# Causal attention and ternary feed-forward: one bank of maxima per step copied by ScalarE, banks from a table, chunks normalised inside the attention loop, feed-forward unrolled to eight tiles

**Profiler page.** How to read it: one execution, slowest core, us unless ns; L and a number is a source line. 1 busy time by engine, 2 the same in 40 slices (tenths; PEclk the granted TensorE clock), 3 DMA queues, 4 the chain that set the end, 5 groups by cost and what they waited for, 6 DMA issues and landing times. The chain is left out here.

```text
span 2431.6 us, 40685 instructions
## 1 busy us (share of the span) xinstructions
PE 2338.7 (96%) x15360; PEld 1403.5 (58%) x15360; DVE 1759.6 (72%) x4155; ACT 1437.3 (59%) x2830; POOL 176.6 (7%) x245
## 2 busy tenths in 40 slices
PE   5999999999999999999999999999899999799997
PEld 3544544455445445555544555454588887588886
DVE  6889888888889887888878888895335543444543
ACT  3466666677777777777767777779523332332331
POOL 1110000111000101100010210001000000000000
PEclk7899999999999999999999999999899999899999
DMA  4000001100000200000020100205400000400000
GB/s 130 18 18 18 19 18 32 42 18 19 19 13 7 51 23 19 19 19 18 1 53 19 25 12 19 70 1 191 141 1 9 9 1 9 151 1 9 9 1 18
DMA packets 43289, 77.19 MB, mean 32 GB/s; under 512 B 10448, under 2 KB 20688, under 8 KB 41680
## 3 DMA queue, kind: packets, MB, share of 16 engines
q1 hardware_dynamic: 37344, 54.60, 8.3%
q0 software_dynamic: 5744, 19.92, 2.5%
HBM read 36.73 MB, written 4.19 MB: 17 GB/s over the span
## 5 line engine op out<-in xcount | busy, mean ns | idle before, releaser
L530 ACT ACTIVATE PR<-bank 128x512 f32<-128x512 f32 (+3 forms) x2304 | 1108.6, 569 | 334.1 <-PE bank L773 332.0
L598 DVE TENSOR_REDUCE pm<-bank 128x1 f32<-128x512 f32 x1792 | 1118.0, 683 | 195.0 <-PE bank L748 187.0
L787 PE MATMUL bank<-PR,V 128*17 128x512 f32 (+3 forms) x4608 | 561.1, 564 | 2.0 <-ACT PR L530 1.2
L1125 PE MATMUL bank<-e_hid,e_h_sb 128*128 128x512 f32 x2048 | 478.1, 395 | 0.0
L768 PE MATMUL bank<-MR,ones 64*128 64x512 f32 (+3 forms) x2304 | 455.6, 387 | 2.7 <-ACT MR L521 0.7
L1125 PEld LDWEIGHTS bank<-e_hid,e_h_sb 128*128 128x128 f32 x2048 | 384.8, 188 | 92.0
L952 ACT ACTIVATE e_tmp<-bank,e_s_sb 128x512 f32<-128x512 f32 x128 | 88.3, 690 | 342.5 <-PE bank L1125 341.9
L768 PEld LDWEIGHTS bank<-MR,ones 64*128 64x128 f32 x2304 | 228.2, 185 | 76.8 <-ACT PR L530 32.1
L748 PE MATMUL bank<-KA,QX 64*128 64x512 f32 (+2 forms) x992 | 252.6, 451 | 8.4 <-DVE pm L598 2.2
L1070 DVE CAST e_hid<-e_tmp 128x512 fp32r<-128x512 f32 x128 | 54.5, 426 | 267.7 <-ACT e_tmp L952 267.7
L748 PEld LDWEIGHTS bank<-KA,QX 64*128 64x128 f32 x992 | 125.7, 183 | 207.5 <-DVE pm L598 124.2
(11 more groups left out here) (97 smaller groups left out, 1627.6 us busy)
## 6 DMA issues: line engine op xcount, KB each, us to landing
e_h_sb<-in_h_dram POOLq DMA_DIRECT2D x4, 4096.0 KB, 20.8
xnT<-in_h_dram SPq DMA_DIRECT2D x8, 1024.0 KB, 6.1
KA<-qk_hi SPq DMA_DIRECT2D x96, 64.0 KB, 2.2
KA<-qk_lo SPq DMA_DIRECT2D x96, 64.0 KB, 2.2
QX<-qk_hi SPq DMA_DIRECT2D x80, 64.0 KB, 2.2
QX<-qk_lo SPq DMA_DIRECT2D x80, 64.0 KB, 2.3
xres<-in_x_dram SPq DMA_DIRECT2D x8, 512.0 KB, 7.3
out_dram<-e_y SPq DMA_DIRECT2D x8, 512.0 KB, 2.9
```

The costliest lines, as they stand in the source:

```text
L530: act.activation(PR[:, s % NPB, h, off:QB], ring_bank("score", s, h)[:, off:QB], ACT.Exp).then_inc(exp_done, 1)
L598: dve.reduce_max(pm[:, B % 2, i, a, p, 2 + c:3 + c], bank[:, :], AX.X).then_inc(mx_done, 1)
L787: last = pe.matmul(ACC[32 * h:32 * h + VW, off:QB], V[:, v_tile(B, t), GH * (B // NJ % 2) + h, :], PR[:, s % NPB, h, off:QB], start=(t == ...
L1125: last = pe.matmul(RING[(4 + n) % NR][:, :], w[:, c, P * o:P * (o + 1)], hid[:, (T + layer) % 2, part, c, :], start=(c == 0 and part == 0) ...
```

**Timings so far.**

| | before |
|---|---|
| time, median of 3 runs (lowest to highest) | 2429.91 us (2429.7 to 2430.32) |
| the profiled execution: time / span | 2433.38 us / 2431.6 us |
| PE busy | 2338.7 us, 96% |
| VectorE (DVE) busy | 1759.6 us, 72% |
| ScalarE (ACT) busy | 1437.3 us, 59% |
| GpSimd (POOL) busy | 176.6 us, 7% |

**Reference program.**

```python
# x: (1, 4096, 256) fp32, 16 heads of 16
xn = (x - mu) * rsqrt(var + LN_EPS) * gamma + beta
q, k, v = split(einsum('bne,fe->bnf', xn, w_qkv), 3)     # to heads, q scaled by d ** -0.5
sim = where(causal_mask, neg, einsum('bhqd,bhkd->bhqk', q, k))
out = einsum('bhqk,bhkd->bhqd', softmax(sim), v)
x = layernorm(x + out)
h = silu(x @ w1.T * s1) * (x @ w2.T * s2)                # 256 -> 1024, ternary weights
h = gelu(h @ h1.T * h1s); h = gelu(h @ h2.T * h2s)       # 1024 -> 1024
x = layernorm(x + h @ w3.T * s3)                         # 1024 -> 256
```

**Modification.** Four parts. (1) In `Schedule`, a bank use no longer takes bank `n % NRING` but the one that a small table-making model expects to be free first. The first unit after `av` in a step, if it is not on the diagonal, is "relayed": ScalarE copies its bank 0 to one of three SBUF buffers and VectorE reduces the copy, after it has reduced bank 1. (2) On diagonal banks one masked maximum over the whole width, written in place in PSUM, stands for a reduce plus a masked reduce over the last 128 columns. (3) Only chunks 0 and 1 are normalised ahead of the first step, by VectorE; chunks 2 to 7 are normalised by GpSimd and transposed between the steps, each some steps ahead of its projection. (4) The feed-forward is one straight program of eight tiles, with no loop and no clearing; the last tile's four row groups are normalised and stored one by one.

```diff
+LENGTHS = {"qk": (1900, 1100), "v": (1900, 500), "maxT": (600, 500), "acc": (600, 400)}
+DEVIATIONS = ((0, 1), (1, 2), (2, NJ))
+INTRO_QK = 2
+SCALE_LEAD, NORM_LEAD = 4, 2
...
+            if B < NJ:
+                for stage, lead in (("scale", SCALE_LEAD), ("norm", NORM_LEAD)):
+                    if (stage, B) != ("scale", 2):
+                        after.setdefault(max(0, s - lead), []).append((stage, B))
...
+        self.relay, after = {}, False
+        for op in self.ops:
+            if op[0] == "score":
+                after = False
+            if op[0] == "av":
+                after = True
+            if op[0] == "unit" and after:
+                after = False
+                if maxima_of(op[1])[op[2]][1] < op[1] % NJ:
+                    self.relay[op[1:]] = len(self.relay)
...
+        def take(use):
+            nonlocal now
+            n = min(range(NRING), key=lambda n: back[n])
+            now = max(now, back[n] + 105)
+            bank[use], former[use], holder[n], back[n] = n, holder[n], use, math.inf
+            return n
...
-        for c in range(NJ):
-            ops.append(("stat", c))
-            if c > 0:
-                ops += [("inverse", c - 1), ("scale", c - 1), ("norm", c - 1)]
-            if c in (1, 5):
-                ops.append(("qk", c // 4))
-        ops += [("inverse", NJ - 1), ("scale", NJ - 1), ("norm", NJ - 1), ("qk", 2), ("v", 0)]
+        ops += [("stat", 0), ("inverse", 0), ("scale", 0), ("norm", 0), ("qk", 0)]
+        ops += [("stat", 1), ("inverse", 1), ("scale", 1), ("norm", 1), ("qk", 1), ("v", 0)]
+        ops += [("stat", c) for c in range(2, NJ)] + [("inverse", 2), ("scale", 2)]
...
-        self.bank = {use: n % NRING for n, use in enumerate(uses)}
-        self.former = dict(zip(uses, [None] * NRING + uses))
+        self.bank, self.former = self.take_banks()
...
             def split(B):
...
+            def normalise(c):
+                pool.wait_ge(rstd_done, 3)
+                pool.wait_ge(xnt_ready, EC * c)
+                for i in range(TI):
+                    pool.tensor_scalar(xn[:, i, :], xres[:, TI * c + i, :], mv[:, c, i, 0:1],
+                                       rstd[:, c, i, :], ALU.subtract, ALU.mult).then_inc(xn_done, 1)
...
+            def relay(B, n):
+                k = PLAN.relay[B, n]
+                act.wait_ge(mx_ready, 2 * PLAN.index[B, n] + 1)
+                if k >= NRB:
+                    act.wait_ge(mx_done, mx_count(*relays[k - NRB], 0))
+                act.activation(mx_sb[:, k % NRB, :], ring_bank("unit", B, n, 0)[:, :], ACT.Copy).then_inc(mx_copied, 1)
...
             def maximum(B, n):
...
-                for a in range(2):
+                for a in PLAN.heads(B, n):
+                    if PLAN.relayed(B, n, a):
+                        k = PLAN.relay[B, n]
+                        dve.wait_ge(mx_copied, k + 1)
+                        dve.reduce_max(pm[:, B % 2, i, a, p, 1 + c:2 + c], mx_sb[:, k % NRB, :], AX.X).then_inc(mx_done, 1)
+                        continue
...
-                    before = own_before(B, i, p)
-                    if before:
-                        dve.wait_ge(mx_done, mx_count(*before, a))
-                    if i > 0:
-                        dve.reduce_max(pm[:, B % 2, i, a, p, 1:2], bank[:, 0:P * i], AX.X)
-                    dve.tensor_tensor_reduce(out=masked[:, p, a, :], in0=bank[:, P * i:P * (i + 1)], in1=below[:, :],
-                                             scale=1.0, scalar=-3.0e38, op0=ALU.add, op1=ALU.max,
+                    own = bank[:, 0:P * (i + 1)]
+                    dve.tensor_tensor_reduce(out=own, in0=own, in1=below[:, QB - P * (i + 1):QB], scale=1.0,
+                                             scalar=-3.0e38, op0=ALU.add, op1=ALU.max,
                                              accum_out=pm[:, B % 2, i, a, p, 0:1]).then_inc(mx_done, 1)
...
-        NB = 4
+        NB = NJ
...
-        with nc.Fori(0, NJ // NB) as b:
-            with ExitStack() as ctx_b:
-                program(b)
-            clear(nc, sems)
+        with ExitStack() as ctx_b:
+            program()
```

More of the change, by code:

```diff
@@ L1 @@
+import math
 import concourse.bass as bass
@@ L38 @@
 NRING = 7
+NRB = 3
 MAX_AHEAD = 3
 STACK_AHEAD = 8.0
-INTRO_QK = 3
+LENGTHS = {"qk": (1900, 1100), "v": (1900, 500), "maxT": (600, 500), "acc": (600, 400)}
+DEVIATIONS = ((0, 1), (1, 2), (2, NJ))
+INTRO_QK = 2
+SCALE_LEAD, NORM_LEAD = 4, 2
 def tiles_of(B):
@@ L118, in __init__, with relays @@
                      ("out", NB - 1)]
+        self.relays()
         self.count()
+    def relays(self):
+        self.relay, after = {}, False
[8 more added lines that the diff above has]
+                    self.relay[op[1:]] = len(self.relay)
+        self.mx, done = {}, 0
+        for item in self.items:
+            for a in self.heads(*item):
+                done += 1
+                self.mx[item + (a,)] = done
@@ new lines, in relayed, with heads, take_banks, by_scalar @@
+    def relayed(self, B, n, a):
+        return a == 0 and (B, n) in self.relay
+    def heads(self, B, n):
+        return (1, 0) if (B, n) in self.relay else (0, 1)
+    def take_banks(self):
+        now, act, dve, ended = 0.0, 0.0, 0.0, {}
+        back, holder = [0.0] * NRING, [None] * NRING
+        bank, former = {}, {}
+        def take(use):
[4 more added lines that the diff above has]
+            return n
+        def by_scalar(n, ready, length):
+            nonlocal act
+            act = max(act, ready) + length
+            back[n] = act + 180
+        for op in self.ops:
+            if op[0] == "score":
+                width = (QB - offset(*STEPS[op[1]])) / QB
+                taken = [take(("score", op[1], 2 * op[2] + a)) for a in range(2)]
+                now += 462 * width
+                for n in taken:
+                    by_scalar(n, now + 195, 50 + 427 * width)
+                ended[op[1]] = act + 180
+            if op[0] == "unit":
+                B, n = op[1:]
+                i, c, p = maxima_of(B)[n]
+                width = max_width(B, i, c) / QB
+                taken = [take(("unit", B, n, a)) for a in range(2)]
+                now += 231 * width
+                for a in self.heads(B, n):
+                    b = taken[a]
+                    if self.relayed(B, n, a):
+                        by_scalar(b, now + 195, 477)
+                        dve += 597
+                    else:
+                        dve = max(dve, now + 195) + 64 + 533 * width + (100 if c == B % NJ else 0)
+                        back[b] = dve + 137
+            if op[0] == "av":
+                width = (QB - offset(*STEPS[op[1]])) / QB
+                now = max(now, ended[op[1]]) + 854 * width + 290
+            if op[0] == "norm":
+                for f in range(EC):
+                    n = take(("norm", op[1], f))
+                    now += 440
+                    by_scalar(n, now + 195, 730)
+            if op[0] in LENGTHS:
+                n = take(op)
+                now += LENGTHS[op[0]][0]
+                by_scalar(n, now + 195, LENGTHS[op[0]][1])
+        return bank, former
@@ L235, in attend @@
         xnT = sb("xnT", [P, EC, S])
+        xn = sb("xn", [P, TI, E])
         KA = sb("KA", [P, NKA, 2, QB], fp32r)
@@ L247, in attend @@
         acc_sb = sb("acc_sb", [P, QB])
-        pm = sb("pm", [P, 2, TI, 2, 2, NJ + 1])
+        mx_sb = sb("mx_sb", [P, NRB, QB])
+        pm = sb("pm", [P, 2, TI, 2, 2, NJ])
         rowmax = sb("rowmax", [P, NX, TI, 2, 2])
         mneg = sb("mneg", [P, TI, P], fp32r)
-        below = sb("below", [P, P])
-        masked = sb("masked", [P, 2, 2, P])
+        below = sb("below", [P, QB])
         sums = sb("sums", [P, TI, GH, VW])
@@ L263, in attend @@
         low_max = sb("low_max", [P, 1], int32)
-        xn = PR[:, NPB - 1, :, :].rearrange("p h q -> p (h q)").rearrange("p (s i e) -> p s i e", s=2, i=TI)
         chunks = [xnT[:, 0, WC * slot:WC * (slot + 1)].bitcast(int32) for slot in range(2)]
-        low_row = masked[0:1, 0, 0, :]
+        low_row = below[0:1, 0:P]
         ored = xnT[:, 1, 0:WC].bitcast(int32)
@@ L295, in attend @@
         rowmax_done = sem("rowmax_done")
+        mx_copied = sem("mx_copied")
         mneg_hi = sem("mneg_hi")
@@ L344, in mx_count @@
         def mx_count(B, n, a):
-            return 2 * PLAN.index[B, n] + a + 1
+            return PLAN.mx[B, n, a]
         def stack_count(B):
             return 8 * 16 * (B + 1)
+        relays = list(PLAN.relay)
         CUTS = [0]
@@ L473, in _ @@
                     split(op[1])
+                if op[0] == "scale" and op[1] > 1:
+                    normalise(op[1])
                 if op[0] == "out":
@@ L487, in _, with deviation @@
         def _(act):
-            def deviation(c):
-                act.wait_ge(stat_done, 2 * TI * (c + 1))
-                act.activation(std[:, c, :, :], mv[:, c, :, 1:2], ACT.Sqrt, bias=eps[:, :]).then_inc(std_done, 1)
+            def deviation(n):
```

(112 more changed lines are left out.)

10 lines of the change are left out of this document (3 added, 7 removed).

**Predicted.** The prediction took TensorE, tied to VectorE in the attention, as the bound. Gains of 45 + 25 + 3 + 12 = 85 us gave 2345 us, between 2290 and 2395 us.

**Outcome.** Run time went down by 2.5%.

| | before | after |
|---|---|---|
| time, median | 2430.11 us (2429.7 to 2432.12, 4 runs) | 2368.08 us (2367.58 to 2370.69, 4 runs) |
| ratio of the times | | 0.9745, 95% interval 0.9728 to 0.9762 |
| profiled execution: span | 2431.6 us | 2369.0 us |

What follows compares the result with a forecast made beforehand.

Steps and rivals of the forecast that it cites:

- The seam and the tail: Feed-forward and end: the seam goes entirely, 22 us plus some 3 us of clock recovery; the tail gives about 3 us.
- ScalarE's copies as an earlier release of a bank and not as relief for VectorE: Attention steps: VectorE still reduces all 512 columns, only the bank comes free earlier; costs ScalarE about 0.5 us a copy.
- 0.08 us a step over 576 steps: Attention steps: 45 us gained from ScalarE's copies, the table of banks and the single masked maximum together.
- this floor: Attention steps with a copy: three engines are filled for 2.6 of 2.7 us, so the gain is bounded.
- The earlier first score: Start: six of eight chunks leave, first score perhaps 20 us earlier; their work returns inside the steps, 12 us net.
- The way to the other side: Attention: copies delay exponents, value products wait 0.2 us in 576 steps, 115 us lost, 2505 us; chance of slower 0.05.

**Why the prediction was right, and which sizes were off.**

The direction, the range and the two causes were right; two terms of the sum were too large. The forecast was 2345 us and the kernel took 2368.1 us, 62 us less than before. By removal from the changed kernel, the 62 us come from two parts of nearly equal weight: the feed-forward without a loop, and the PSUM banks that ScalarE's copies free early. With the feed-forward put back to two passes of four tiles the kernel took 2395.9 us, 27 us more. With ScalarE's copies taken out it took 2396.6 us, also 27 us more. Banks in strict rotation cost 5.6 us (the intervals just overlap) and diagonal banks reduced in two parts 2.7 us (inside the interval), and normalising all chunks ahead of the first step cost nothing (0.0001 in the ratio). These add up to 62.4 us; parts that share the same steps need not add up, so the match proves little by itself.

- **The seam and the tail, 25 + 3 us forecast.** Right. Behind the last value product the changed kernel is 29 us shorter, of them 4.5 us in the tail. The forecast read the seam from the gap in TensorE's rows. The slow stretch behind the gap is in the trace before too: the granted clock was 0.50 from 2085.6 to 2090 us, which is the 1.2 GHz level, and 0.95 in the next 10 us. With the two passes put back 24.5 of the 29 us returned in the trace; the cause of the other 4.6 us is open.

- **ScalarE's copies as an earlier release of a bank and not as relief for VectorE.** Right, and shown. With the same copies and the same reduces, but each bank held until VectorE was done with the copy, the kernel took 2413.8 us, 45 us more than the changed one and 18 us more than without copies. What TensorE waited for was small: in a plain step before, the second unit's second bank came about 0.1 us late, and the value product followed 0.45 us behind the unit, against 0.34 us after. A reduce of the copy took 678 ns and one of the bank 682 ns, so 395 of them save 395 x 0.004 = 1.6 us of VectorE's time. The Trainium skill ("VectorE: DVE Perf Modes", the section on the TRN2 errata) gives VectorE 58 fixed cycles for an operand in SBUF and 120 for one in PSUM. At its 0.96 GHz that would be an estimated 65 ns less for each reduce of a copy and 25 us in all, near the measured gain; the trace does not agree (4 ns), and the late release, which keeps the reduces from SBUF and loses the gain, shows that it is not the cause.

- **0.08 us a step over 576 steps, 45 us for ScalarE's copies, the table of banks and the single maximum on diagonal banks.** This is the mis-sized term. It measured 27 + 5.6 + 2.7 = 35 us by removal, of which only the copies' 27 us are clear of the noise. A plain step has four banks of scores, one value product and two units, a unit being a pair of matmuls whose row maxima VectorE takes. Its gain was slightly larger than forecast, 0.10 us (2.69 to 2.59 us), but not all 576 steps have it. A copy falls on 395 steps. In 339 of them TensorE has nothing but scores, units and a value product, and they gained 33.1 us, which is about 0.10 us each. The 56 with a projection or a transposition gained nothing (3.3 us more; one of 5.2 us took 5.2 us again), and the last block, whose steps have no units, took 64.8 us before and after. A gain of one kind of step should have been multiplied by the number of such steps. It also had little room to grow: in two steps after the change ScalarE is busy for 5.18 of 5.18 us, in each step with four exponents in 2.07 us and a copy in the remaining 0.52 us. The forecast had this floor (2.6 us) and was right in it.

- **The earlier first score, 20 us forecast and 12 us net.** Wrong in both. The score came 12.4 us earlier (43.34 for 55.75 us). In the first steps the moved work came back at once: at 48.54 us a chunk is transposed and at 51.37 us projected, between the first scores and the first value product, which is only 7.2 us earlier than before. With all chunks normalised ahead of the first step the first value product came 5.75 us later than after the change, and the first group was 7.1 us shorter, so nothing was left. The forecast took 8 us for six chunks inside the steps. They cost all that their absence at the start gave: 5.5 us between the first score and the first value product (19.05 against 13.55 us) and 7.1 us in the first group, 4.7 us of it in the five steps that transpose a chunk. TensorE has little free time there (busy for 236.6 of the 237.6 us from 62.39 to 300 us), though ScalarE has some (177.4 us).

- **The way to the other side**, exponents delayed by the copies (115 us lost), did not come about. The copy takes only the time in which ScalarE had waited for TensorE: 0.63 us in each plain step without copies, none with them. The late release shows how near it is: with the same copies but the banks held longer the kernel took 18 us more than without copies.

The Trainium skill ("Perfetto Trace Analysis", the section on optimization strategy) says that the same gap repeating on the engine that should be saturated can mean that there is not enough SBUF or PSUM for the next tile. The trace agrees: one bank of maxima in four released early took 0.10 us off a repeating step of 2.69 us, while TensorE's busy share told nothing of it: it was 98% of the span in the changed kernel (2369.0 us), without copies (2395.2 us) and with the late release (2412.7 us).

**What to carry to other kernels.**

Where an in-order engine waits for a ring of buffers, a copy by a third engine can pay if it ends the hold on the buffer and fits into that engine's waits; look for that idle time in the repeating step first, and stop where the third engine is full. Multiply a gain per step by the steps that have it, not by all. Work moved from a start-up into a loop is free only where the loop's engines have room (here it gave back all that it had gained), and a loop of few passes around a long program is worth a look at its seam: here 27 us for one seam, the second load of the weights and the end.

**What the runs showed of the hardware that was not expected.**

A max-reduce of 128x512 fp32 by VectorE takes the same time from SBUF (678 ns) as from PSUM (682 ns). A masked maximum over 512 columns written back into PSUM takes 720 ns, the one over 128 columns into SBUF took 282 ns. The read of the accumulator has a row of its own, of 141 ns (a mean over all widths) and 83 ns (groups by form, after from 350 to 1450 us, then before from 400 to 1500 us):

```profile
L699 DVE CUSTOM_DVE_ANT_0 bank<-bank,below 128x512 f32<-128x512 f32 x88 | 58.4, 720 | 10.9 <-PE bank L844 10.2
L699 DVE DVE_READ_ACCUMULATOR2_ANT pm<- 128x1 f32 x363 | 51.0, 141 | 0.0
```

```profile
L605 DVE CUSTOM_DVE_ANT_0 masked<-bank,below 128x128 f32<-128x128 f32 x359 | 97.8, 282 | 3.0 <-PE bank L748 2.5
L605 DVE DVE_READ_ACCUMULATOR2_ANT pm<- 128x1 f32 x359 | 29.9, 83 | 0.0
```

The two durations must not be added. The read's row begins before the masked maximum's has ended, and VectorE's next instruction begins with the read. Over 256 columns it is 0.39 us from one masked maximum to the next, and not 0.47 + 0.14 us (VectorE timeline after):

```profile
119.07 0.47 DVE L699 CUSTOM_DVE_ANT_0 bank<-bank,below 128x256 f32<-128x256 f32 x1
119.46 0.14 DVE L699 DVE_READ_ACCUMULATOR2_ANT pm<- 128x1 f32 x1
119.46 0.47 DVE L699 CUSTOM_DVE_ANT_0 bank<-bank,below 128x256 f32<-128x256 f32 x1
```
